# A graph network on one core: the record scatters of its convolution layer placed by the steps of four products and in three linear stages, the attention tables stored in two transfers

## The edit

`move_records` gets a third argument, `steps`. With it, a scatter whose share of the list is past step s waits until PE has finished s steps of the product (`used`); with 0 it goes out at once, as before. The 448 scatters are cut into seven parts: 77 in each of P1, P2, P3 and DR, by their 35 steps (DSTEPS), and 36 in FL, 68 in W2 and 36 in W3, without waits. The store of h is cut into partitions 0 to 111 (EVEN = 112) and 112 to 124.

```diff
-def move_records(m, tiles):
+def move_records(m, tiles, steps=0):
-    def also(block, used):
+    def also(block, used=None):
         c0 = m.moved
         m.moved = c0 + tiles
         moved = m.sem("moved")
         @block.gpsimd
         def _(pool):
             for c in range(c0, c0 + tiles):
+                step = (c - c0) * steps // tiles
+                if step:
+                    pool.wait_ge(used, step)
                 pool.indirect_dma_start(
...
-                   scaled_take(m, lambda q: vT[:, q * NODES:(q + 1) * NODES]), move_records(m, 160))
+                   scaled_take(m, lambda q: vT[:, q * NODES:(q + 1) * NODES]), move_records(m, 77, DSTEPS))
...
-    feature_linear(nc, m, vT, "L1_gnn_W1", m.cols[:, col_at("L1_gnn_b1"):][:, 0:4], m.bufa[:, 0:4 * NODES])
+    feature_linear(nc, m, vT, "L1_gnn_W1", m.cols[:, col_at("L1_gnn_b1"):][:, 0:4], m.bufa[:, 0:4 * NODES],
+                   move_records(m, 36))
...
-    bn_linear(nc, m, HT, bns, "L1_gnn_W2", HID, lambda t: halves[:, :, t, :])
+    bn_linear(nc, m, HT, bns, "L1_gnn_W2", HID, lambda t: halves[:, :, t, :], move_records(m, 68))
...
-                           move_records(m, 160 if half == 0 else NT1 - m.moved))
+                           move_records(m, 77, DSTEPS))
...
-    bn_linear(nc, m, HT, bns, "L1_gnn_W3", D, lambda t: upper[:B, t * D:(t + 1) * D])
-    dense_rows(nc, m, m.by_src, rows_of(upper), Ring([slot(m.bufa, i) for i in range(4)]))
+    bn_linear(nc, m, HT, bns, "L1_gnn_W3", D, lambda t: upper[:B, t * D:(t + 1) * D], move_records(m, 36))
+    dense_rows(nc, m, m.by_src, rows_of(upper), Ring([slot(m.bufa, i) for i in range(4)]),
+               move_records(m, NT1 - m.moved, DSTEPS))
...
-                sp.dma_start(rowsa[:, :, 0:D], hb3[:, :, 0:D]).then_inc(tables, 16)
+                sp.dma_start(rowsa[0:EVEN, :, 0:D], hb3[0:EVEN, :, 0:D]).then_inc(tables, 16)
+                sp.dma_start(rowsa[EVEN:B, :, 0:D], hb3[EVEN:B, :, 0:D]).then_inc(tables, 16)
...
-                sp.wait_ge(tables, 48 if l == 2 else 32)
+                sp.wait_ge(tables, 64 if l == 2 else 48)
```

More of the change, by code:

```diff
@@ L34 @@
 EU = 8
+EVEN = 112
 GSRC = 13 * B
@@ L42 @@
 KS = 5
+DSTEPS = NCH * (NBLK // KS)
 EG = EU // 2
@@ L2125, in gcn, with feature_linear @@
                            scaled_take(m, lambda q, out=out: out[:, q * NODES:(q + 1) * NODES], bias),
-                           move_records(m, 160 if half == 0 else NT1 - m.moved))
+                           move_records(m, 77, DSTEPS))
     HT = lambda f: (m.bufa if f < 2 else m.bufb)[:, f % 2 * NODES:(f % 2 + 1) * NODES]
     batch_stats(nc, m, HT, 2, bns)
-    bn_linear(nc, m, HT, bns, "L1_gnn_W3", D, lambda t: upper[:B, t * D:(t + 1) * D])
-    dense_rows(nc, m, m.by_src, rows_of(upper), Ring([slot(m.bufa, i) for i in range(4)]))
-def feature_linear(nc, m, src, wname, bias, dst):
+    bn_linear(nc, m, HT, bns, "L1_gnn_W3", D, lambda t: upper[:B, t * D:(t + 1) * D], move_records(m, 36))
+    dense_rows(nc, m, m.by_src, rows_of(upper), Ring([slot(m.bufa, i) for i in range(4)]),
+               move_records(m, NT1 - m.moved, DSTEPS))
+def feature_linear(nc, m, src, wname, bias, dst, also):
     with nc.cleanup_on_exit():
@@ L2139, in feature_linear @@
         with nc.Block() as block:
+            also(block)
             @block.sync
@@ L2201, in _, with bn_linear @@
                                bias=m.cst[:, C_EPS:C_EPS + 1]).then_inc(std_ready, 1)
-def bn_linear(nc, m, HT, bns, wname, wide, dst):
+def bn_linear(nc, m, HT, bns, wname, wide, dst, also):
     with nc.cleanup_on_exit():
```

## The computation

```
def _gcn_conv(x, W, b, s, d, norm, n):
    h = x @ W
    msg = h[s] * norm[:, None]
    agg = jax.ops.segment_sum(msg, d, num_segments=n)
    return agg + b
...
x = _bn_relu(_gcn_conv(node_feat, W1, b1, s, d, norm, n), g1, be1)   # 256 -> 512
x = _bn_relu(_gcn_conv(x, W2, b2, s, d, norm, n), g2, be2)           # 512 -> 512
x = _gcn_conv(x, W3, b3, s, d, norm, n)                              # 512 -> 256
```

## The kernel as it stood

| | us |
|---|---|
| time, median of 3 runs (8373.68 to 8387.83) | 8383.3 |
| the profiled execution | 8384.27 |
| its span, first to last instruction | 8382.5 |
| PE busy (64% of the span) | 5349.6 |
| PEld busy | 3475.2 |
| DVE busy (38%) | 3223.4 |
| POOL busy (24%) | 2052.2 |
| ACT busy (13%) | 1128.0 |
| the 448 scatters of L257 on POOL: busy, mean of one | 429.0, 0.957 |

### Its profile

How to read it: one execution, slowest core, us unless ns; L and a number is a source line. 1 busy time by engine, 2 the same in 40 slices (tenths; PEclk the granted TensorE clock), 3 DMA queues, 4 the chain that set the end, 5 groups by cost and what they waited for, 6 DMA issues and landing times. The chain is left out here.

```text
span 8382.5 us, 69241 instructions
## 1 busy us (share of the span) xinstructions
PE 5349.6 (64%) x19879; PEld 3475.2 (41%) x19880; DVE 3223.4 (38%) x6729; ACT 1128.0 (13%) x2424; POOL 2052.2 (24%) x2171
## 2 busy tenths in 40 slices
PE   0004778959674498495895938875769954427455
PEld 0003333435443144142584734443557743325354
DVE  9206997763504001000101135556641132236701
ACT  0000330000011002000200212221013311110011
POOL 1772210000011701514002025553000026640022
PEclk9999999989787599596996967876979975558678
DMA  2000223427221141142242635553510025645255
GB/s 90 3 3 10 87 86 110 154 74 242 96 105 53 58 136 39 50 145 69 96 156 68 218 100 154 160 152 104 188 41 11 11 74 176 178 129 178 68 175 165
DMA packets 485451, 882.65 MB, mean 105 GB/s; under 512 B 89668, under 2 KB 382624, under 8 KB 482368
## 3 DMA queue, kind: packets, MB, share of 16 engines
q1 hardware_dynamic: 393360, 676.71, 23.9%
q0 software_dynamic: 91824, 202.62, 9.0%
HBM read 625.89 MB, written 253.24 MB: 105 GB/s over the span
## 5 line engine op out<-in xcount | busy, mean ns | idle before, releaser
L1837 PE MATMUL acc<-bufa,bufb 125*128 125x500 f32 (+1 forms) x3060 | 1285.0, 560 | 281.5 <-issue 246.2
L792 POOL DMA_INDIRECT bufa<-tablea,list x832 | 791.4, 951 | 1685.7 <-DVEq L2518 1066.1
L1837 PEld LDWEIGHTS acc<-bufa,bufb 125*128 125x128 f32 x3060 | 556.3, 196 | 896.8 <-issue 858.9
L257 POOL DMA_INDIRECT edges_sorted<-list,slots x448 | 429.0, 957 | 819.6 <-POOLq L2206 384.9
L2821 PE MATMUL ps<-scratch,bufa 128*125 128x264 f32 x1664 | 441.9, 423 | 237.3 <-DVE bufa L817 145.8
L2821 PEld LDWEIGHTS ps<-scratch,bufa 128*125 128x125 f32 x1664 | 331.2, 205 | 347.6 <-issue 283.7
L613 PE MATMUL ps<-bufa 128*128 128x406 bf16 (+2 forms) x1792 | 377.9, 356 | 137.3 <-DVE bufa L596 112.0
L362 POOL DMA_INDIRECT edges<-scratch,slots x391 | 388.9, 995 | 286.5 <-DVE scratch L459 153.7
L596 DVE TENSOR_SCALAR bufa<-bufb,list 128x1625 bf16<-128x1625 f32 x448 | 450.3, 1070 | 0.0
L377 PE MATMUL pd<-bufb,bufa 128*125 128x25 bf16 x391 | 59.0, 267 | 599.3 <-DVE bufb L546 503.4
L1364 POOL DMA_INDIRECT tokens<-bufb,small x125 | 120.1, 961 | 1290.6 <-PEq L1359 1253.4
(11 more groups left out here) (520 smaller groups left out, 8335.7 us busy)
## 6 DMA issues: line engine op xcount, KB each, us to landing
bufa<-by_src SPq DMA_DIRECT2D x100, 1250.0 KB
passed<-bufa SPq DMA_DIRECT2D x208, 512.0 KB
bufa<-passed SPq DMA_DIRECT2D x208, 512.0 KB
bufa<-by_dst SPq DMA_DIRECT2D x60, 1250.0 KB
bufb<-in_L_ffn_W SPq DMA_DIRECT2D x128, 512.0 KB
by_dst<-bufa SPq DMA_DIRECT2D x50, 812.5 KB
by_src<-bufa POOLq DMA_DIRECT2D x30, 1250.0 KB
slot<-by_src SPq DMA_DIRECT2D x20, 1250.0 KB
```

What stands on the lines that cost most here:

```text
L257: pool.indirect_dma_start(out=m.lsorted, out_offset=bass.IndirectOffsetOnAxis(ap=m.slots[:, c:c + 1], axis=0), in_=m.list[:, c * PF:(c + 1 ...
L792: pool.indirect_dma_start(out=rows(t % RT), out_offset=None, in_=table, in_offset=bass.IndirectOffsetOnAxis(ap=lst[:, t, 0:1].bitcast(I32) ...
L1837: mm = pe.matmul(acc[c % 2][q][:, 0:w], x(k)[:, q * P:(q + 1) * P], ring.of(s)[:B, kk, 0:w], start=(k == 0), stop=(k == NBLK - 1))
```

## Forecast, written ahead of the run

Arrears of POOL's scatters, drained slower than issued, were taken to hold PE at 2.80 us a pair. From 8384 us: products -416, last product +4, linear stages +55, store -26 gave 8001 us, range 7935 to 8115.

## On the chip

New time over old: 0.9652, so faster.

| | before | after |
|---|---|---|
| time, median, us | 8380.9 | 8087.6 |
| ratio, with its 95% interval | | 0.9652 (0.9637 to 0.9667) |
| profiled execution / its span, us | 8384.27 / 8382.5 | 8087.02 / 8085.2 |
| mean granted TensorE clock | 0.826 | 0.844 |

The change makes the kernel 3.5% faster. The profiled execution goes through the stages as follows. A length is from the first row of a stage on SP or DVE to the first of the next.

What follows compares the result with a forecast made beforehand.

Steps and rivals of the forecast that it cites:

- Products: Part 1, P1 to P3: paced scatters build no arrears, PE stays fast, each takes 276 us; gain 416 us.
- the sum without its barrier: Predicted length of P1: start, 30 fast steps, last chunk with 11 scatters and their landing, 1 us barrier; 276 us in all.
- Last product: Part 2, DR: 77 scatters added beside shorter pairs; only the 11 of the last chunk count, +4 us.
- Linear stages: Part 3, FL, W2 and W3 with unpaced scatters: +6, +43 and +6 us, together +55 us.
- the rule that PE turns slow 43 us after the first scatter: Applied to FL, W2 and W3: scatter arrears slow PE from then until drained, pairs at 2.80 us; gives +55 us.
- The drain: Behind POOL's queue: each scatter needs 1.38 us to drain while POOL issues one in 1.26 us, so arrears build up.
- The bounds of 0 and 160: Linear stages' loss: 0 if arrears form too late there, 160 us if slow from first matmul until drain.
- Store: Part 4, store of h, layers 2 and 3: cut in two it uses all DMA engines, ending with DVE; 26 us less.
- Slow from the start: Rival: linear stages slow from the start, as their shorter pairs make PE ask for more; 8106 us, chance 0.07.
- scatters count by number: Rival: from the 35th scatter in each product, each costs its 1.38 us at the slow beat; 8206 us, chance 0.06.
- hold PE one by one: Rival: each scatter holds PE for its whole 1.38 us, arrears or not; slower than before, 8475 us, chance 0.05.

Runs made afterwards that it cites:

- rates: Probe: all 448 records moved in DR, scatter copies elsewhere (P1 150, P2 210 over 30 steps; P3 77 at once; FL 28); P1 272.9, P2 314.6, P3 324.2, FL 68.9 us.
- pace_only: Kernel before, its 160, 160 and 128 scatters left in P1 to P3 but with waits over the first 30 steps, store cut; ratio 0.9465 to before.
- wide_steps: Changed kernel with 112 scatters in each of four products over the first 30 steps, none in linear stages or last chunks; ratio 0.9467 to the kernel before.
- bursts: Probe: records moved in DR; 180 scatter copies per product, 6 a step, 30 every fifth, 60 every tenth step: 273.2, 287.0, 384.8 us; FL with 20, 59.2 us.
- kinds: Probe: records moved in DR; P1 160 gathers, P2 160 plain transfers, P3 160 scatters of 64 records, all at once: 429.4, 274.9, 434.2 us; W2 with 20, 94.6 us.

## Review

### Why the prediction was right, and where it was off

**Products, -416 predicted, -390.6 measured.** The mechanism held: with pauses between the scatters PE keeps its pace, and it ended 272 us from the start of P1, where the sum without its barrier has 271. Mis-sized was the end, by 8 to 9 us a product. The last scatter's 1.26 us, "2 us until the last has landed" and "1 us for the barrier" are 9.3 us from its issue to the next stage's first row in P1: 5 us more, because POOL's DRAIN of 6.34 us, 0.08 for each scatter of the stage, was put at nothing. The other 3 lie in the burst. It began 260.8 us into P1 instead of 259.4, since the sum has 2 us for the start of the clock where its own row gives 3.2 (37.21 less 34.0); and it waited once more for a step of PE (2987.94 to 2990.56).

**Last product, +4 predicted, +11.1 measured.** Five of the 7 us are the same term: 9.3 us from the last scatter's issue (4195.35) to the next stage (4204.65).

**Linear stages, +55 predicted, +109 measured.** The step that failed is the rule that PE turns slow 43 us after the first scatter, "whatever PE has done by then". Three products agreed on 43 us because they ran the same work beside the scatters, and there PE is the last to be stopped. In the linear stages ACT and DVE are late from 12 to 22 us on (13.9 in FL of the change, 12 to 16 in that of rates, 18 to 22 in W2 of the change). PE stops after 60 to 64 pairs, when it is 32 pairs ahead of what ACT or DVE has taken: 21, 35 and 19 us behind the first scatter in FL, W2 and W3. So what PE has done by then does count. The drain was right: 1.38 us assumed, 1.40 measured. W2 came close (+51 for +43) because PE is held there pair by pair as the prediction has it, from 35 us instead of 43; FL and W3, with 36 scatters, were put almost wholly inside the 43 us and lost 27 and 31 instead of 6. The bounds of 0 and 160 held the 109.

**Store, -26 predicted, -26.0 measured.** Right in both layers.

**The sum of what was off** is 25 + 7 + 54 = 86 us, which is the distance from the forecast. The time lies in the range because the range was drawn to hold linear stages that are slow from the start, not because the forecast had their onset.

**Rivals.** "Slow from the start" was the nearest in time (8106); its reason, shorter pairs, has something in it, since the shorter the instructions the sooner they are late, but none was late from the start. That scatters count by number, or hold PE one by one, is excluded by pace_only: 160 in a product cost nothing with pauses.

### What to carry to other kernels

Spread POOL's indirect transfers, gathers as well as scatters, over the work beside them by waiting on that work's own count, with a pause behind every few (here up to 6 in 8.4 us, at 1.4 us each), and keep them out of a stage's last steps; where they stand matters less. Behind the last one comes a DRAIN of 0.08 us for each, which costs nothing as long as the stage's other work is still running (wide_steps). Beside work in small instructions that another engine has to take over at once, that engine is already late after about a dozen in a row, while the engine that works shows its first pause 7 to 17 us later; 20 in a row cost 9 us in FL (bursts) and none in W2 (kinds). All times here were taken with instructions recorded; whether the slow beat is there without that is not shown (see below). Before a delay seen in one stage is carried to another, ask which engine learns of it first: there it was SP's loads, hidden by the ring.

### What the runs showed of the hardware

- While POOL's indirect transfers run unbroken, a pair of f32 on PE comes in 2.80 us and an instruction on DVE in 1.40, once they are held. The spacings of ACT's and DVE's late rows are whole multiples of 0.70 us (4.2 and 9.1 in FL, 14.0, 21.7 and 22.4 in W2), so something passes in beats of 0.70. That a pair takes four of them and an instruction of DVE two is read from 2.80 and 1.40 alone; in FL a tile of four pairs took 6 or 13 beats and not 16. It begins after 83 and 99 instructions on DVE (166 to 198 notices by that reading), 27 us after the first scatter in P2, 12 to 16 in FL, and ends when the transfers are drained, 1.39 to 1.40 us each where others are held. What queue this is, why 0.70, and why the 1.10 us reductions (1.8 notices a us) are never held, is open. The Trainium skill (NOTIFIC — the notification-queue block, Overflow: three behaviours, one of which stalls the engine) describes records of instructions that, when the block's internal queue is full, hold their producer. That would look like this; but no run here was made without such records, since every time in this study comes with its span and clock, so whether the beat exists without them is not shown.
- A stage that n of POOL's transfers end last is over 3.6 us + 0.08 n after the last one, n counted from the last pause of 2 us, which came after 113 of them. The 0.08 n is DRAIN at the end of POOL's program (6.34 us for 77, 9.2 for 112). In P1 of the change the last bytes moved by 2997 us, and DRAIN ran from 2996.6 to 3003.0; what it does, and why 113, is open. The scatters of 64 records in kinds paused after 128 and had a DRAIN of 8.4 us for 160, which the sum does not give.
- 125 partitions of 1 KB rows were stored at 106 GB/s with a third of the DMA engines' time, 112 and 13 in two transfers at 314 GB/s with all of it.
